# Attention and a ternary FFN on eight cores: tile 14 projected chunk by chunk, and the last tiles' work put in another order

**Profile.** How to read it: one execution, slowest core, us unless ns; L and a number is a source line. 1 busy time by engine, 2 the same in 40 slices (tenths; PEclk the granted TensorE clock), 3 DMA queues, 4 the chain that set the end, 5 groups by cost and what they waited for, 6 DMA issues and landing times.

```text
span 524.7 us, 8336 instructions; the slowest of 8 cores (518.7 to 524.7 us)
## 1 busy us (share of the span) xinstructions
PE 459.9 (88%) x2674; PEld 241.2 (46%) x2674; DVE 263.2 (50%) x502; ACT 198.0 (38%) x337; POOL 87.8 (17%) x48
## 2 busy tenths in 40 slices
PE   0277667799899999999999999999999999999925
PEld 0244333244344444444444444444476766676512
DVE  3777984476787834260533434260524633566252
ACT  0688994367535561423233233323221011110140
POOL 5997891000182000000000000000000000000010
PEclk9987898699999999999999999999999999999968
DMA  8987798700000000002012020202111622100101
GB/s 225 326 243 242 214 294 181 143 2 1 0 2 2 0 1 1 1 1 81 40 41 80 1 81 2 81 1 80 41 41 41 200 81 81 41 22 22 40 40 80
DMA packets 11592, 40.64 MB, mean 77 GB/s; under 512 B 1184, under 2 KB 1184, under 8 KB 11552
## 3 DMA queue, kind: packets, MB, share of 16 engines
q1 hardware_dynamic: 10368, 37.75, 21.9%
q0 software_dynamic: 1184, 2.36, 3.1%
HBM read 34.08 MB, written 8.39 MB: 81 GB/s over the span
## 4 chain that ended last, share of the span: by engine, by line
PE 75%; DMA 6%; DVE 6%; issue 6%; ACT 4%; SPq 1%; DVEq 0%; POOL 0%; ACTq 0%; POOLq 0%
PE pb L658 32%; PE pb L736 10%; PE pb L712 9%; PE pb L669 6%; PE pb L650 6%; DMA hx<-xb 5%; PE pb L631 4%; PE pb L622 3%; PE pb L613 2%; ACT PT L489 2%; DMA y<-hx 2%; PE pb L725 1%; PE pb L683 1%; DVE pmax L286 1%; SPq L194 1%
## 5 line engine op out<-in xcount | busy, mean ns | idle before, releaser
L658 PE MATMUL pb<-PT,xn 128*128 128x512 bf16 x768 | 195.7, 381 | 1.7 <-DVE xqT L302 0.9
L521 ACT ACTIVATE PT<-pb 128x512 bf16<-128x512 f32 x128 | 74.3, 598 | 143.2 <-PE pb L650 143.2
L658 PEld LDWEIGHTS pb<-PT,xn 128*128 128x128 bf16 x768 | 74.6, 98 | 92.7 <-issue 11.0
L286 DVE TENSOR_REDUCE pmax<-pb 128x1 f32<-128x512 f32 x128 | 85.5, 688 | 31.6 <-PE pb L631 31.5
L358 DVE SCALAR_TENSOR_TENSOR hx<-pb,rinv,hx 128x512 f32<-128x512 f32 x24 | 16.9, 746 | 105.6 <-PE pb L712 81.8
L253 POOL TENSOR_SCALAR PT<-PT,tst 128x1024 f32<-128x1024 f32 x2 | 2.2, 1118 | 343.8 <-DVE tst L418 343.8
L669 PE MATMUL pb<-PT,xn 128*128 128x256 bf16 x512 | 59.2, 273 | 0.0
L712 PE MATMUL pb<-VOc,OT 128*128 128x512 bf16 x256 | 57.7, 379 | 0.0
L613 PE MATMUL pb<-ident,xn 128*128 128x128 bf16 x256 | 23.6, 250 | 36.7 <-ACT xn L481 18.1
L669 PEld LDWEIGHTS pb<-PT,xn 128*128 128x128 bf16 x512 | 49.8, 98 | 8.4
L631 PE MATMUL pb<-xkT,xqT 66*128 66x512 bf16 x128 | 49.5, 390 | 1.7 <-ACT xqT L496 0.9
(11 more groups left out here) (84 smaller groups left out, 345.1 us busy)
## 6 DMA issues: line engine op xcount, KB each, us to landing
PT<-xb SPq DMA_DIRECT2D x30, 512.0 KB, 7.0
hx<-xb SPq DMA_DIRECT2D x18, 512.0 KB, 4.5
y<-hx SPq DMA_DIRECT2D x12, 512.0 KB, 2.7
PT<-wt SPq DMA_DIRECT2D x8, 512.0 KB, 4.9
VOc<-vo POOLq DMA_DIRECT2D x1, 2048.0 KB, 22.8
y<-PT SPq DMA_DIRECT2D x4, 512.0 KB, 2.6
KQT<-kq POOLq DMA_DIRECT2D x1, 256.0 KB, 8.4
```

The lines of the kernel that those rows point to most:

```text
L286: e.reduce_max(out=pmax[:, NG * t + j:NG * t + j + 1], in_=pb[S1_BANK[s]][:], axis=AX).then_inc(v_s1, 1)
L521: e.activation(out=PT[n % 2][:, 512 * kb:512 * kb + 512], in_=pb[2 + kb % 2][:], func=AF.Exp).then_inc(a_exp, 1)
L658: last = e.matmul(pb[c % 2][:], xn[:, 1024 * kb + 128 * c:1024 * kb + 128 * c + 128], PT[n % 2][:, 512 * kb:512 * kb + 512], start=(kb == ...
```

**Starting point.**

| what | value |
|---|---|
| time, median of 3 runs | 526.28 us (526.23 to 529.12) |
| the profiled execution's own time | 527.38 us |
| its span, slowest core | 524.7 us (cores 518.7 to 524.7) |
| TensorE matmuls, busy | 459.9 us, 88% |
| VectorE, busy | 263.2 us, 50% |
| ScalarE, busy | 198.0 us, 38% |
| GpSimd, busy | 87.8 us, 17% |
| chain that ended last | TensorE 75%, DMA 6%, VectorE 6%, issue 6%, ScalarE 4% |

**Computes.**

```python
def layernorm(x, eps=1e-5):                  # over the last axis
    ...
x = L0_attn_x                                # (4, 4096, 1024) float32; Q, K: (64, 1024); VO: (1024, 1024)
h = layernorm(x)
xq, xk = h @ Q.T, (h @ K.T)
attn = softmax(xq @ xk.T / sqrt(1024))
x = x + attn @ (h @ VO)
h = layernorm(x)
w_scale = mean(abs(weight)) + 1e-8           # weight: (1024, 1024)
w_quant = clip(round(weight / w_scale), -1, 1)
a_scale = max(abs(h), axis=-1) + 1e-8
a_quant = round(clip(h / a_scale * 127, -128, 127))
y = x + (a_quant @ w_quant.T) * (w_scale * a_scale / 127)
```

**Patch.** The tiles 8 to 13 take a slot distance of four instead of five. VO 14 is cut into its chunks: chunks 0 to 6 lie in slots 120 to 127, chunk 7 behind the last slot. FFN 13 leaves slot 127 and stands behind VO 15. On VectorE, `front` is split into `residual` and `stats`, in a new order; the rounding of tile 15 goes from GpSimd and ScalarE to VectorE (`round_last`). On ScalarE the rounding of tile 14 comes before the centring of tile 15. FFN 15 runs one half of its columns after the other, each with its own signal, eviction and store.

```diff
-VO_SLOT.update({97 + 5 * (t - 8): t for t in range(8, 14)})
+VO_SLOT.update({97 + 4 * (t - 8): t for t in range(8, 14)})
...
-FF_SLOT[127] = 13
+VC_SLOT = {120: (0, 1, 2), 121: (3,), 123: (4,), 125: (5,), 127: (6,)}
...
-TAIL = [("V", 14), ("V", 15), ("T", 14), ("F", 14), ("T", 15), ("F", 15)]
+TAIL = [("V", 15), ("F", 13), ("T", 14), ("F", 14), ("T", 15), ("F", 15)]
...
-PAIRS += [("V", 14, 4), ("V", 15, 0), ("F", 14, 2), ("F", 15, 4)]
+PAIRS += [("V", 14, 4), ("V", 15, 0), ("F", 13, 2), ("F", 14, 4), ("F", 15, 0)]
...
+                if t == NQ - 1:
+                    e.wait_ge(v_out, 2 * t + 1)
+                    e.dma_start(out=y[128 * t:128 * (t + 1), 0:512], in_=hx_of(t)[:, 0:512]).then_inc(d_o[t % 2], 16)
+                    e.wait_ge(v_out, 2 * t + 2)
+                    e.dma_start(out=y[128 * t:128 * (t + 1), 512:1024], in_=hx_of(t)[:, 512:1024]).then_inc(d_o[t % 2], 16)
+                    continue
...
+            def round_last():
+                t = NQ - 1
+                h = hnt[t - TC]
+                e.wait_ge(v_sc, 2)
+                own(e.tensor_scalar(out=h, in0=h, scalar1=tst[:, 8 * t + 6:8 * t + 7], scalar2=MAGIC,
+                                    op0=OP.mult, op1=OP.add))
+                settle()
+                e.wait_ge(t_aT, t - 1)
+                e.tensor_scalar(out=aq[t % 2][:], in0=h, scalar1=MAGIC, scalar2=None,
+                                op0=OP.subtract).then_inc(v_aq, 1)
...
-                e.wait_ge(t_f, t + 1)
                 for eh in range(2):
+                    e.wait_ge(t_f, t + 1 + (eh if t == NQ - 1 else 0))
...
-            front(14)
+            residual(14)
+            stats(14)
+            residual(15)
+            back(14)
+            stats(15)
             out_rows(13)
-            front(15)
-            back(14)
             back(15)
+            round_last()
             settle()
             out_rows(14)
             out_rows(15)
...
             centre(14)
             rstd2(14)
+            rounded()
             centre(15)
             rstd2(15)
-            rounded(14)
             evict_aT(14)
-            rounded(15)
             evict_aT(15)
...
+            def project_chunk(c):
+                t = NQ - 2
+                b = PAIR_OF["V", t]
+                if c == 0:
+                    pair_free("V", t)
+                e.wait_ge(a_ot, DC * NB + c + 1)
+                for eh in range(2):
+                    last = e.matmul(pb[b + eh][:], OT[1][:, 512 * c + 128 * (t % 4):512 * c + 128 * (t % 4) + 128],
+                                    VOc[:, 1024 * c + 512 * eh:1024 * c + 512 * eh + 512],
+                                    start=(c == 0), stop=(c == DC - 1))
+                if c == DC - 1:
+                    last.then_inc(t_vo, 1)
...
+                if t == NQ - 1:
+                    for oh in range(2):
+                        for j in range(DC):
+                            last = e.matmul(pb[b + oh][:], aT_of(t)[:, 128 * j:128 * j + 128],
+                                            wq[:, 1024 * j + 512 * oh:1024 * j + 512 * oh + 512],
+                                            start=(j == 0), stop=(j == DC - 1))
+                        last.then_inc(t_f, 1)
+                    return
...
+                    for c in VC_SLOT.get(k, ()):
+                        project_chunk(c)
+            project_chunk(DC - 1)
             for kind, t in TAIL:
```

More of the change, by code:

```diff
@@ L216, in _ @@
             e.wait_ge(d_o[0], 16 * (NQ // 2))
-            e.wait_ge(d_o[1], 16 * (NQ // 2))
+            e.wait_ge(d_o[1], 16 * (NQ // 2 + 1))
         @block.gpsimd
@@ L248, in _ @@
                                 op0=OP.min, op1=OP.max).then_inc(g_clip, 1)
[L250 to L254, removed]
+            e.wait_ge(v_sc, 1)
+            e.tensor_scalar(out=hnt[0], in0=hnt[0], scalar1=tst[:, 8 * TC + 6:8 * TC + 7], scalar2=MAGIC,
+                            op0=OP.mult, op1=OP.add).then_inc(g_round, 1)
         @block.vector
@@ L387, in chain, with residual @@
                                 op0=OP.subtract).then_inc(v_aq, 1)
-            def front(t):
-                s = tst[:, 8 * t:8 * t + 8]
+            def residual(t):
                 b = PAIR_OF["V", t]
                 h = hxt[t - TL]
-                q = 12 * (t % 2)
                 e.wait_ge(t_vo, t + 1)
@@ L400, in front, with stats @@
                                            in1=h[:, c], op0=OP.mult, op1=OP.add).then_inc(v_hop, 1)
+            def stats(t):
+                s = tst[:, 8 * t:8 * t + 8]
+                h = hxt[t - TL]
+                q = 12 * (t % 2)
                 for eh in range(2):
@@ L457, in _ @@
                         chain(VO_SLOT[k])
-                    if k in FF_SLOT and k < LAST - 1:
+                    if k in FF_SLOT:
                         out_rows(FF_SLOT[k])
-            front(14)
+            residual(14)
[3 more added lines that the diff above has]
+            stats(15)
             out_rows(13)
-            front(15)
-            back(14)
             back(15)
+            round_last()
             settle()
@@ L561, in evict_aT, with rounded @@
                 e.copy(out=aT_of(t), in_=pbh[6]).then_inc(a_aT, 1)
[L563 to L566, removed]
+            def rounded():
+                e.wait_ge(g_round, 1)
+                e.wait_ge(t_aT, TC - 1)
+                e.activation(out=aq[TC % 2][:], in_=hnt[0], func=AF.Copy, bias=-MAGIC).then_inc(a_aq, 1)
             def centre(t):
@@ L715, in proj_out @@
                 last.then_inc(t_vo, 1)
+            def project_chunk(c):
[10 more added lines that the diff above has]
+                    last.then_inc(t_vo, 1)
             def apose(t):
-                if t < TC:
-                    e.wait_ge(v_aq, t + 1)
+                if t == TC:
+                    e.wait_ge(a_aq, 1)
                 else:
-                    e.wait_ge(a_aq, t - TC + 1)
+                    e.wait_ge(v_aq, t + 1 if t < TC else t)
                 if t:
```

**After the run.** The kernel now needs 1.5% less time.

The changed kernel takes 520.07 us (median of 4 runs, 518.39 to 520.72); the kernel before, timed beside it, 527.7 us. The ratio is 0.9849 with a 95% interval of 0.982 to 0.9877: about 1.5% faster, some 7.9 us. The span of the slowest core fell from 524.7 to 516.9 us. That core is now core 2; before it was core 7, so the two pages show different cores, and stages are compared over all eight cores. In some runs, whatever the kernel, the cores of one die ran at a lower clock and the time was 4 to 12% longer; all times and ratios here leave such runs out.

The account below looks back on a forecast made before the run. TensorE bounds the kernel up to the last attention product, then a serial chain. 2.0 + 2.0 - 0.6 + 1.1 = 4.5 us gained, 6.1 if the clock holds; half of that clock term gives 520.9 us, between 518.9 and 523.2.

Parts of the forecast that it names:

- Tile 14's chain gets 2 us shorter on VectorE: End of tile 14's projection to its transpose: about 10.0 us instead of 12.1, as FFN 13's eviction and tile 15's statistics leave.
- The last FFN and store in halves give 1.1 us: End of the kernel: half a store instead of a whole one behind the last matmul gives about 1.1 us.
- the prediction's two sources: Behind the last matmul: the 1.1 us was to come from one 0.7 us eviction and some landing of the store.
- VO 14, the projection of tile 14, ends 2 us earlier: Before the tail on TensorE: tile 14's projection ends near 493.0 us instead of 494.9, 2 us gained.
- TensorE's waits for reloaded rows grow from 2.2 to 3.8 us: Before the tail: residual rows still wait for reloads at four slots, so 3.8 us of stalls where the timeline has 2.2.
- the wait for tile 11's store and reload: Before the tail: out rows 9 end at 436.7, chain 11 begins at 444.8; that pace was claimed not to change.
- from 1.0 to 2.9: TensorE at tile 11's transpose, still at 452.9 us: a wait of about 2.9 us where it waited 1.0.
- The prediction's 491.7 us for the last product: End of the last attention product on TensorE: near 491.7 us instead of 488.0, after added stalls and 2.6 us of chunks.
- ScalarE's new order costs 0.6 us behind the transpose of tile 14: Tail: ScalarE centres tile 15 before it evicts tile 14's transpose, which costs 0.6 us.
- Even odds that the clock holds in the shorter pause, 1.6 us: FFN 14: the pause shrinks to 3 us; if the granted clock holds, at even odds, 1.6 us more is gained.
- The slower case, TensorE at half clock up to the end: TensorE at 1.2 GHz from tile 14's transpose on: both FFNs take 6.8 us each, about 527.5 us; slower had chance 0.04.
- The chunks of VO 14: Before the last product ends: six chunks of tile 14's projection add 2.6 us, 0.43 each.

**Why the prediction held, and which terms were mis-sized.**

The main cause of the measured outcome is the order of TensorE's work at the end. FFN 13 used to stand ahead of the projection of tile 14, from which the last serial chain starts; now it stands behind the projection of tile 15, where TensorE had been idle. The pause before the transpose of tile 14 fell from 8.65 to 3.05 us. With FFN 13 put back ahead of the last two chunks of that projection, and nothing else changed, the pause was 6.50 us on all eight cores, one FFN (3.45 us) longer, and the ratio to the kernel before rose from 0.985 to 0.990 (the two intervals overlap slightly, the pauses do not). On one chip this kernel took 523.5 us, where one that differs from the changed kernel only in projecting tile 14 in one piece took 520.9. FFN 13's place is the largest single part: 3.0 to 3.45 of the 7.4 us that the stretches from tile 8's residual to the end became shorter by. The other parts are tile 14's chain (2.2 us) and the last FFN in halves (1.3 us).

- *Tile 14's chain gets 2 us shorter on VectorE*: right. From tile 14's residual to its transpose 11.87 us became 9.71 on every core. Putting tile 15's statistics back ahead of tile 14's scaling, with the old rounding on GpSimd and ScalarE, cost 1.49 us of it; the rest, 0.7 us, is FFN 13's eviction, which no longer holds up tile 15's residual (it starts 3.45 us after tile 14's with the eviction moved, 4.14 us in the kernel before; this part is read from the rows and had no run of its own).
- *The last FFN and store in halves give 1.1 us*: right in size. From the start of FFN 15 to the end of the span the eight cores took a median of 8.2 us before and 6.9 after, and about 8.1 again with the whole eviction and store put back. The later half has one 0.75 us eviction behind the last matmul instead of 1.41 us, and behind the eviction the end came in 2.4 us instead of 3.1 (medians): the prediction's two sources, about equal.
- *VO 14, the projection of tile 14, ends 2 us earlier: FFN 13 is out of its way, but TensorE's waits for reloaded rows grow from 2.2 to 3.8 us*: FFN 13 was right, the waits were not, and this is the largest error of the sum. The stretch to tile 14's residual shrank by 3.7 us, FFN 13's 3.45 and little else; the waits were 0 to 1.4 us on the eight cores after the change and 0.8 to 2.6 before. Two things were misread. The pace was not set by reloads alone: with five slots between the tiles VectorE waits up to 2.7 us for ScalarE's scale of tiles 10 and 12, and TensorE 0.42 us behind it at both transposes on every core; in the changed kernel no core has this wait. And the wait for tile 11's store and reload, 8.08 us on the slowest core, was taken as fixed: on all cores it was 6.9 to 8.8 us in the two kernels with five slots, and 6.2 to 7.5 us in every kernel with four. Why it is shorter there was not tried. Only at the transpose of tile 11, whose rows are reloaded, did TensorE's wait grow as forecast in direction, from a median of 0.4 us to 1.0, and not from 1.0 to 2.9. In sum the distance gives nothing that shows: with VO 14 in one piece, five slots instead of four gave the same time (0.985 and 0.986 of the kernel before). The prediction's 491.7 us for the last product is also 0.5 us below its own terms (488.0, 2.6 and 1.6 make 492.2); its 493.0 for VO 14 goes with 492.2.
- *ScalarE's new order costs 0.6 us behind the transpose of tile 14*: not seen in the sum. FFN 14 starts 2.46 us after the transpose's start; before, 2.42 on six of the eight cores (on the other two the first record is missing). On the five cores where the transpose ran at the full clock (0.61 us instead of 1.01), TensorE waited 0.4 us longer for its eviction (1.85 us instead of 1.41): the cost was there, and the faster transpose paid it. On the other three the wait was 1.45 us, and the cost next to nothing. With the old order of the last chains back, the two cores with a fast transpose started FFN 14 after 2.02 us.
- *Even odds that the clock holds in the shorter pause, 1.6 us*: it did not. FFN 14 took 4.9 to 6.3 us after the change and 5.1 to 5.9 before; FFN 15, at the full clock, 3.6. The 0.8 us counted for it did not come. The slower case, TensorE at half clock up to the end, did not come either; its 527.5 us was also 1 us more than its terms give (526.3 - 4.5 + 1.5 + 3.2).
- *The chunks of VO 14*, which the prediction counted as moved work and not as a gain: right. With VO 14 in one piece behind the last product the kernel took 0.9857 of the kernel before, against 0.9849 in chunks.

The errors partly cancelled, so it is in part luck that the time came out so near: 1.7 us more than counted from the stretch up to tile 14's residual, 0.6 us not lost at ScalarE, 0.8 us not gained from the clock. The measured 520.1 us lies in the stated range, below the 520.9 us forecast. As a gain the miss is larger: 5.4 us were forecast, and the ratio gives 7.9 (0.0151 of 526.3); the kernel before took 527.7 us beside the changed one and not 526.3, which hides part of it.

**What to carry to other kernels.**

Where an engine idles before the end of a chain, look for independent work that stands ahead of the chain's start on the same engine and move it into the idle time: nearly its whole duration comes off the end, here 3.45 us of the pause and about 2.6 us of the kernel's time for one FFN. Cutting the chain's own first work into pieces between other work of the same queue moves nothing, since the queue has the same work ahead of it (0.9857 of the kernel before in one piece, 0.9849 in chunks). And a wait for a DMA, or its landing, read from one core is a sample, not a constant: take it from all cores before it goes into a sum. Before a wait is put down to a reload, look whether a tile without a reload has it too.

**What the hardware showed that was not expected.**

A pause of 3.05 us, with a second wait of 1.4 to 1.9 us behind the short transpose, cost TensorE about as much as one of 8.65 us: FFN 14 took a median of 5.2 us on the eight cores, before 5.4. On the slowest core of the changed kernel the granted clock was 1.00 up to 496.6 us, 0.87 on average in the pause, 0.50 (1.2 GHz against 2.4) around the transpose and 0.67 over FFN 14. On five of the eight cores the transpose still ran at the full clock and FFN 14 behind it did not: the short transpose between two waits did not keep the clock up. No run separates the pause from the second wait. In the kernel with a pause of 6.50 us FFN 14 took 5.0 to 5.9 us. The Trainium skill, in "TensorE: Matmul & The Clock Gate", section "HAM oscillation — how this bites in real kernels", states that waits in TensorE's work, when they last long enough, put it back to half rate. This trace agrees that it falls, with FFN 14 at 5.33 us against 3.6 for FFN 15.

A store of half the size lands 0.6 us sooner, but not on every core. From the DMA part of the page after, and the same row of core 7:

```profile
y<-PT SPq DMA_DIRECT2D x3, 512.0 KB, 2.6
y<-PT SPq DMA_DIRECT2D x2, 256.0 KB, 2.4
...
y<-PT SPq DMA_DIRECT2D x2, 256.0 KB, 2.0
```

On five of the eight cores the median of the two half stores is 2.0 us, on three, the slowest core among them, 2.4 to 2.5. There the last store landed late: the end came 3.1 to 3.3 us behind the last eviction, on the five others 2.3 to 2.4 us. Why was not tried. The Trainium skill, in "DMA: Bandwidth & Descriptors", section "Anatomy of one DMA — SWDGE (gpsimd) path", puts about 2 us of a transfer down to a fixed cost, on another issuing path than this store's. These rows agree that most of a store's time does not go with its bytes; the fixed part that they leave is 1.4 us, an estimate from 2.6 us whole and 2.0 us for half.
